# Cross-attention and a mixture of experts in one kernel: first six expert units laid into attention's last group

## What was changed

Seven experts' weights are loaded and split before attention ends instead of five. For that the two stacks of q and k, one for the even and one for the odd groups, get buffers of their own, and the weights are laid over them in steps: two over the buffers of the projections, two over the stack of the last group but one, three over the last group's. The low parts of the early weights are made on GpSimd and no longer on VectorE. The first batch's second norm, gating and combine weights come a group earlier. Six gate/up products and four down products lie inside attention's last group and its end; all six use the same pair of banks. The softmax sums of the last group come from TensorE alone (products with a vector of ones), without additions on GpSimd. In all batches the second norm's small steps go to GpSimd and its large one to ScalarE, and the logits' products take the high and low gate weights side by side (16 matmuls in place of 24). The output of a batch is copied out of its banks by two engines, and its two halves are stored from two buffers. Several hand-set times in attention are moved by fractions of a step.

```diff
-NEARLY = 5
+
+
+FIRST_W, SECOND_W, NEARLY = 2, 4, 7
+FIRST_UNITS = 6
...
+N_SMALL2 = 8 + 2 + 2 + 3 * 4 + 5
+N_LN1, N_LN2, N_GROWS, N_GATE = N_SMALL1 + 4, N_SMALL2 + 4, 3 + rsqrt_steps(1) + 3, 16
...
-        for a in range(2):
+        for a in range(2 if g < NG - 1 else 0):
             for i in range(3):
-                at(t + (2.7, 2.8, 5, 11.3, 14.6, 14.7)[3 * a + i], ("e_add", g, a, i))
-        at(t + 10.6, ("attend", g, 0))
+                at(t + (2.7, 2.8, 5.9, 11.2, 14.3, 15.8)[3 * a + i], ("e_add", g, a, i))
+        at(t + 10.8, ("attend", g, 0))
...
-    norm, gating = chain("ln2", N_LN2, 0), chain("gating", N_GATE, 0)
+
+    t = 16 * (NG - 3)
+    for i, s in enumerate(chain("ln2", N_LN2, 0)):
+        at(t + 1.3 + 0.4 * i, s)
     t = 16 * (NG - 2)
-    at(t + 8.4, ("second_starts",))
-    at(t + 9.6, ("early_w", 0))
-    at(t + 10.3, ("early_w", 1))
-    for i, s in enumerate(norm):
-        at(t + 4.9 + 0.3 * i, s)
+    at(t + 0.4, ("second_starts",))
+    at(t + 1.9, ("turn_x2", 0, 0))
+    at(t + 2.5, ("turn_x2", 0, 1))
+    at(t + 2.8, ("early_w", 0))
+    at(t + 8.6, ("early_w", 1))
+    for i, s in enumerate(chain("gating", N_GATE, 0)):
+        at(t + 6.3 + 0.4 * i, s)
+    at(t + 14.5, ("turn_c", 0), *[("load_c", m) for m in range(NC)])
     t = 16 * (NG - 1)
-    at(t, ("early_w", 2))
-    at(t + 1.8, ("turn_x2", 0, 0))
-    at(t + 3.6, ("turn_x2", 0, 1))
-    at(t + 6.1, ("early_w", 3))
+    at(t + 3.4, ("early_w", 2))
+    at(t + 5.6, ("early_w", 3))
     at(t + 14.8, ("early_w", 4))
-    for i, s in enumerate(gating):
-        at(t + 7.5 + 0.5 * i, s)
+    at(t + 19.6, ("early_w", 5))
+    at(t + 20.3, ("early_w", 6))
+    for i, s in enumerate(chain("ln2", N_LN2, 1)):
+        at(t + 16.5 + 0.4 * i, s)
+    at(t + 3.6, ("gate_up", 0), ("load_c", NC))
+    at(t + 7.4, ("gate_up", 1), ("load_c", 1 + NC))
+    at(t + 11.6, ("gate_up", 2), ("load_c", 2 + NC))
+    at(t + 17.2, ("gate_up", 3), ("load_c", 3 + NC))
+    at(t + 24.9, ("gate_up", 4), ("load_c", 4 + NC))
+    at(t + 27.2, ("gate_up", 5), ("load_c", 5 + NC))
+    at(t + 18.8, ("down", 0))
+    at(t + 21.2, ("down", 1))
+    at(t + 21.3, ("down", 2))
+    at(t + 27.2, ("down", 3))
+    at(t + 27.4, ("y", B - 1, 1, 0))
+    at(t + 31.1, ("y", B - 1, 1, 1), ("out_y", B - 1, 1, 0))
+    at(t + 33.9, ("out_y", B - 1, 1, 1), ("first_ends",))
     out.sort()
-    steps = [s for _, _, s in out]
-    for s in (("turn_r", NG - 1), ("norm_u", NG - 1), ("hi_u", NG - 1)):
-        steps.remove(s)
-    return steps + [("turn_c", 0), ("turn_r", NG - 1), ("norm_u", NG - 1), ("hi_u", NG - 1), ("y", B - 1, 1, 0),
-                    ("out_y", B - 1, 1, 0), ("y", B - 1, 1, 1), ("out_y", B - 1, 1, 1), ("first_ends",)]
+    return [s for _, _, s in out]
...
-    for n in range(len(TODO) + LAG):
+    for n in range(FIRST_UNITS, len(TODO) + LAG):
...
-                if e < 10:
-                    run(c, 3)
-                if e == 10:
-                    run(c)
-                    out.append(("turn_x2", b + 1, 0))
-                if e == 11:
-                    out.append(("turn_x2", b + 1, 1))
+                if e < 9:
+                    run(c, 4)
+                if e in (9, 10):
+                    out.append(("turn_x2", b + 1, e - 9))
...
+PAIR = [0 if n < FIRST_UNITS else (n - FIRST_UNITS + 1) % 2 for n in range(len(TODO))]
+PAIR_BEFORE = [max((m for m in range(n) if PAIR[m] == PAIR[n]), default=None) for n in range(len(TODO))]
...
+        half_at = nc.sbuf_base
+        QS, KS = [], []
+        for z in range(2):
+            QS.append(s1(f"q_stack{z}", [128, 4, S], F32R))
+            KS.append(s1(f"k_stack{z}", [128, 4, S], F32R))
+            if z == 0:
+                last_at = nc.sbuf_base
         late_at = nc.sbuf_base
...
+        assert place[0] + FIRST_W * 24 * D <= half_at, "these come where the projections' buffers were"
+        assert place[0] + SECOND_W * 24 * D <= last_at, "and these on the stacks of the last group but one"
+        assert place[0] + NEARLY * 24 * D <= late_at, "and these on the last group's"
+        WX = s2("weights2", [128, E + 1, 6 * D], F32R)
         YT = s2("yt", [128, 2, S])
-        OB = s2("ob", [128, 2, D])
+        OB = s2("ob", [128, 2, 2, D])
...
+        def place_free(e):
+
+            return sem("s_t"), 16 * NG - (16 if e < SECOND_W else 0)
...
+                    if g == NG - 1:
+                        ps = own_bank(step) if part == 0 else bank(sums_step(g))
+                        for k in (0, 1) if part == 0 else (2, 3):
+                            for i in range(4):
+                                ins = engine.matmul(ps[32 * i:32 * i + 32, :], ON[:, :],
+                                                    EB[:, SLOTS[8 * g + 4 * (i // 2) + k], i % 2, :], start=k == 0, stop=k == 3)
+                    elif part == 1:
...
-                    lp = own_bank(step)[:, 0:4 * E].rearrange("p (q e) -> p q e", q=4)
+                    lp = own_bank(step)[:, 0:8 * E].rearrange("p (q e) -> p q e", q=4)
                     for q in range(4):
                         tok = slice(128 * q, 128 * q + 128)
-                        ins = mms(lp[:, q, :], [y for k in range(2) for y in
-                                                hi3(X2h[:, b % 2, k, tok], X2l[:, b % 2, k, tok], GTh[:, k, :], GTl[:, k, :])])
+                        both = GT[:, :, :, :].rearrange("p k a e -> p k (a e)")
+                        engine.matmul(lp[:, q, :], X2h[:, b % 2, 0, tok], both[:, 0, :], start=True, stop=False)
+                        for k in range(2):
+                            engine.matmul(lp[:, q, 0:E], X2l[:, b % 2, k, tok], GT[:, k, 0, :], start=False, stop=False)
+                        ins = engine.matmul(lp[:, q, :], X2h[:, b % 2, 1, tok], both[:, 1, :], start=False, stop=True)
...
+                    if n == 0:
+                        pe.wait_ge(sem("max"), len(MAXES))
+                    before = PAIR_BEFORE[n]
                     for a in range(2):
-                        if n >= 2:
-                            pe.wait_ge(*((sem("silu"), n - 1) if a == 0 else (sem("hq"), n - 1)))
+                        if before is not None:
+                            pe.wait_ge(sem("silu" if a == 0 else "hq"), before + 1)
                         terms = [y for k in range(2) for y in
                                  hi3(GUh[:, e, a, k, :], GUl[:, e, a, k, :], X2h[:, z, k, :], X2l[:, z, k, :])]
-                        mms(GP[(2 * n + a) % 4], terms).then_inc(sem("gu"), 1)
+                        mms(GP[n][a], terms).then_inc(sem("gu"), 1)
...
+                    if e == 0:
+                        for z in range(2):
+                            for h in range(4):
+                                act.wait_ge(sem(f"stack{z}{h}"), 96 * B)
+                    if FIRST_W <= e < NEARLY:
+                        act.wait_ge(*place_free(e))
...
+                elif kind == "ln2" and step[2] >= N_SMALL2:
+                    _, b, i = step
+                    q = i - N_SMALL2
+                    act.wait_ge(sem("ln2"), N_SMALL2 * (b + 1))
+                    if b > 0:
+                        act.wait_ge(sem("x2_t"), 2 * b)
+                    else:
+                        act.wait_ge(sem("x_t"), 2 * B)
+                    copy(XM[:, q, :], X1[:, 4 * b + q, :], ACT.Identity, bias=NMR2[:, q:q + 1], scale=RS2[:, q:q + 1]).then_inc(
+                        sem("xm"), 1)
...
-                        copy(YT[:, :, :], YP[:, :, :]).then_inc(sem("yt"), 1)
+                        copy(YT[:, 0, :], YP[:, 0, :]).then_inc(sem("yt0"), 1)
...
-                elif kind == "early_w":
-                    e, i = step[1], W_AT[step[1]] - 1
-                    gh = GUh[:, e].rearrange("p a k h -> p (a k) h")
-                    gl = GUl[:, e].rearrange("p a k h -> p (a k) h")
-                    dve.wait_ge(sem("w_hi"), 2 * i + 1)
-                    engine.tensor_tensor(gl, WR[:, e % NR, 0:4, :], f32(gh), ALU.subtract).then_inc(sem("w_lo"), 1)
-                    dve.wait_ge(sem("w_hi"), 2 * i + 2)
-                    engine.tensor_tensor(DNl[:, e, :], WR[:, e % NR, 4:6, :].rearrange("p a b -> p (a b)"),
-                                         f32(DNh[:, e, :]), ALU.subtract).then_inc(sem("w_lo"), 1)
...
+                elif kind == "down":
+                    b, e = TODO[step[1]]
+                    if e == E:
+                        dve.wait_ge(sem("dn"), step[1] + 1)
+                        if b > 0:
+                            dve.wait_ge(sem("y_t"), 2 * b)
+                        engine.tensor_copy(YT[:, 1, :], YP[:, 1, :]).then_inc(sem("yt1"), 1)
                 elif kind == "store":
                     _, b, half = step
                     i = 2 * b + half
                     o = bank(step).rearrange("p (n d) -> p n d", n=2)
                     dve.wait_ge(sem("y_t"), i + 1)
-                    if i > 0:
-                        dve.wait_ge(sem("st_out"), 16 * i)
```

(117 more changed lines are left out.)

177 lines of the change are left out of this document (63 added, 114 removed).

## The computation

```python
x = x + cross_attention(ctx, layernorm(x), mask)      # 8 heads of 32
x = x + moe(layernorm(x))

# cross_attention: k, v from ctx (512 wide), q from the normed x, masked softmax,
#   concat([normed x, update]) @ W_out.T + b_out
# moe, for xf = the 4096 normed rows:
logits = l2norm(xf) @ l2norm(gate_w).T                # 16 experts
scores = sigmoid(logits)
topk_scores, topk_idx = top_k(scores, 8)
combine = one_hot(topk_idx) weighted by topk_scores / sum(topk_scores)
g, u = xf @ w_gate[e], xf @ w_up[e]                   # 256 -> 128, every expert for every row
y = sum over e of combine[:, e] * ((silu(g) * u) @ w_down[e])
y += (silu(xf @ sw_gate) * (xf @ sw_up)) @ sw_down    # the shared expert
```

## Baseline

| what | before |
|---|---|
| time, median of three runs | 1098.14 us (1098.1 to 1098.49) |
| the profiled execution's own time | 1096.98 us |
| its span in the profile | 1095.2 us |
| TensorE (PE) busy | 1031.6 us, 94% |
| VectorE (DVE) busy | 691.9 us, 63% |
| ScalarE (ACT) busy | 452.4 us, 41% |
| GpSimd (POOL) busy | 357.6 us, 33% |
| chain that ended last, TensorE's share | 85% |

### Its profile

The page is one execution under the profiler, slowest core; times in us unless marked ns, Lnnn a source line. Parts: engine busy times, 40 slices in busy tenths (PEclk is TensorE's granted clock), DMA queues, the critical chain, the costliest instruction groups (busy, mean ns, idle before and its releaser), DMA issues.

```text
span 1095.2 us, 14990 instructions
## 1 busy us (share of the span) xinstructions
PE 1031.6 (94%) x5238; PEld 789.6 (72%) x5238; DVE 691.9 (63%) x1627; ACT 452.4 (41%) x833; POOL 357.6 (33%) x199
## 2 busy tenths in 40 slices
PE   3779999999999996699899999999999999999997
PEld 2656777667766663377788888788888888888885
DVE  6867777777786568568456465465565565565453
ACT  2446566656567554434332323233322322332322
POOL 2368797979788774523200000000000000000000
PEclk9999999999999998799899999999999999999999
DMA  6443433434242232124122121121120120220320
GB/s 211 116 131 74 127 99 89 128 74 132 67 117 71 64 86 60 57 80 132 47 88 77 49 78 58 50 77 49 60 84 32 69 86 22 84 81 26 99 61 19
DMA packets 65610, 87.87 MB, mean 80 GB/s; under 512 B 10656, under 2 KB 31024, under 8 KB 65536
## 3 DMA queue, kind: packets, MB, share of 16 engines
q1 hardware_dynamic: 63936, 85.09, 26.8%
q10 hardware_dynamic: 1600, 1.84, 0.5%
HBM read 56.97 MB, written 4.46 MB: 56 GB/s over the span
## 4 chain that ended last, share of the span: by engine, by line
PE 85%; DVE 7%; ACT 3%; issue 1%; SPq 1%; POOL 1%; DMA 1%; DVEq 0%; ACTq 0%; POOLq 0%
PE ps L610 49%; PE pst L610 17%; PE ps L689 5%; PE ps L716 5%; PE pst L705 5%; PE ps L616 4%; PE ps L723 1%; DVE mx L1115 1%; ACT e_buf L809 1%; DVE qb L1249 1%; POOL e_sums L1303 1%; SPq L561 1%; DVE qb L1244 1%; SPq L496 1%; DVE weights L1163 1%
## 5 line engine op out<-in xcount | busy, mean ns | idle before, releaser
L610 PE MATMUL ps<-x_h,weights 128*128 128x512 f32 x1088 | 367.8, 399 | 0.8 <-DVE x L1108 0.8
L610 PEld LDWEIGHTS ps<-x_h,weights 128*128 128x128 f32 x1088 | 206.8, 190 | 51.0 <-DVE x L1108 1.0
L1115 DVE TENSOR_REDUCE mx<-ps 128x1 f32<-128x512 f32 x256 | 173.6, 685 | 90.9 <-PE ps L689 89.5
L610 PE MATMUL ps<-x_l,weights 128*128 128x512 f32 x544 | 216.0, 397 | 0.0
L809 ACT ACTIVATE hh<-qb 128x512 fp32r<-128x512 f32 x136 | 86.0, 633 | 302.6 <-DVE qb L1249 290.4
L610 PE MATMUL pst<-hh,weights 128*128 128x512 f32 x544 | 197.0, 404 | 0.0
L1244 DVE TENSOR_TENSOR qb<-ps,sg 128x512 f32<-128x512 f32 x136 | 94.0, 691 | 154.9 <-PE ps L610 150.5
L809 ACT ACTIVATE e_buf<-pst 128x512 f32<-128x512 f32 x256 | 149.1, 598 | 90.4 <-PE pst L705 88.5
L1303 POOL TENSOR_TENSOR e_sums<-e_sums,e_buf 128x1024 f32<-128x1024 f32 x64 | 154.3, 2411 | 11.3 <-ACT e_buf L809 4.6
L1251 DVE TENSOR_TENSOR hl<-qb,hh 128x512 fp32r<-128x512 f32 x136 | 94.3, 693 | 95.0 <-ACT hh L809 95.0
L809 ACT ACTIVATE sg<-ps 128x512 f32<-128x512 f32 x136 | 81.1, 596 | 108.5 <-PE ps L610 108.5
(11 more groups left out here) (147 smaller groups left out, 1376.9 us busy)
## 6 DMA issues: line engine op xcount, KB each, us to landing
cb<-combine_scratch SPq DMA_DIRECT2D x128, 256.0 KB, 3.2
q_stack<-q_h SPq DMA_DIRECT2D x128, 64.0 KB, 2.0
k_stack<-k_h SPq DMA_DIRECT2D x124, 64.0 KB, 2.0
ctx_raw<-in_ctxT SPq DMA_DIRECT2D x7, 1024.0 KB, 5.5
x<-in_x SPq DMA_DIRECT2D x8, 512.0 KB, 6.6
q_stack<-q_l SPq DMA_DIRECT2D x64, 64.0 KB, 2.0
out_x<-ob SPq DMA_DIRECT2D x16, 256.0 KB, 2.2
k_stack<-k_l SPq DMA_DIRECT2D x62, 64.0 KB, 2.0
```

What stands on the lines that cost most here:

```text
L610: ins = engine.matmul(dst, lhsT, rhs, start=start and n == 0, stop=stop and n == len(terms) - 1)
L1115: engine.tensor_reduce(MX[:, g % 2, h // 2, h % 2, q:q + 1], bank(step), AX.X, ALU.max).then_inc(sem("max"), 1)
```

## On the chip

Run time went down by 1.5%.

The changed kernel takes 1081.76 us (median of four runs, 1080.32 to 1083.14) against 1098.12 us of the kernel before: a ratio of 0.9849, with a 95% interval of 0.9836 to 0.9861. That is 16.4 us faster, within the range that was given and 10 us short of the forecast. The span of its profiled execution is 1078.1 us, 17.1 less than before.

A forecast was written before the change was run, and what follows sets the result against it. The prediction took TensorE as the bound, nine tenths busy or more nearly everywhere outside the hole. Gains of 20 us (hole), 4 (logits) and 2 (end) sum to 26 us, giving 1072 us, between 1060 and 1086.

The forecast's parts named there:

- The end: End of the kernel: the second store no longer waits behind the first's 2.18 us transfer, 2 us saved.
- The hole in TensorE's work at the end of attention: From attention to the experts: some 32 us of TensorE lost, 22 us of products moved in, 20 us won.
- ScalarE's and VectorE's share of the units: Attention's end: units share both engines with the last exponentials; with shared banks and waits, 20 of 32 us counted.
- The prediction's counter-case: Attention's last group: early units wait for weights split by slower GpSimd or gating weights, clock falls, 1103 us; slower 0.08.
- the slow side: Whole kernel: the outcome that the change makes it slower, chance 0.08, with 1103 us in the strongest case.
- The piece from 411 to 438 us: Slice at attention's end: about 12 of the some 32 us that TensorE loses there.
- The logits' term: Each batch's logits: 16 small products instead of 24, 64 fewer at about 0.1 us save 5 us, counted as 4.
- The second norm's steps on GpSimd: The norm moved to GpSimd: claimed to be off the path, with no time counted for it.

## Afterwards

### Why the prediction held in its range, and where its terms were wrong

The main cause of the 16.4 us is the shorter block of logit products in each batch of the experts. With that part alone put into the kernel before, it took 1088.23 us against 1099.05 on the same chip, 10.8 us less. The end of the kernel gave 2.6 us, and the move of six units into attention's last group, the change's chief part, next to nothing: with the units taken back behind attention the kernel took 1083.70 us, 1.9 more than with them, and the two intervals overlap. The time lay within the stated range by luck in part: two misses of opposite sign offset each other.

- **The hole in TensorE's work at the end of attention was read rightly; the part won from it was not.** The prediction counted 32 us of idle time and half clock there and 20 of it as won by moving 22 us of products in. The first batch's output came 4.5 us earlier. This is the step that failed: it priced TensorE's work and the hole, but not what the other engines must do before TensorE may go on. The prediction named ScalarE's and VectorE's share of the units and took it off as a round sum. One part of the hole, 7 us from 515 to 540 us, did close, but not by the units or the logits: it stays closed with the units taken back (25.00 us busy in 25) and open with the logits' part alone (21.65). There TensorE waited 2.9 us before for the second batch's normed rows, and does not in the changed kernel, where that batch's norm comes earlier; no run takes this part alone.
- **The first thing that was missed is an order, not a size.** The loads of the early weights were placed ahead of the last group's copies into the q and k stacks in the DMA queue, and ScalarE's step for expert 0's weights, which waits for all stacks, ahead of the exponentials. ScalarE stood for 8.5 us and TensorE for 7.0; the clock fell to half in that wait (granted clock 0.50, the 1.2 GHz level) and stayed there for some 13 us of work behind it. With that one step moved 5.7 steps later (a group of attention has 16) the kernel took 1072.33 us, although the loads still stood ahead of the copies: it is the step's place in ScalarE's order that counts. Without the early units the same move gave about as much (1083.70 to 1074.60 us), so the wait does not belong to the units. The prediction's counter-case, attention's last group held up by early weights, was the right kind; it came true in part, on ScalarE and not by slower splitting on GpSimd (TensorE shows no wait for weights from 395 to 560 us), and the prediction put it on the slow side only, not into its sum.
- **The second is the table load.** Units between exponentials make ScalarE change its table: 8 loads of 1283 ns in place of 2. With Tanh in place of SiLU in the first four units, which gives other values and shows only the time, no load stands between them, the kernel has 2 loads again, and it took 1073.70 us, 8 less. The Trainium skill, page "ScalarE: Activation LUTs", section "Table sets: the hidden batching unit", lists tanh in the set of exp and advises to batch calls by set; the trace agrees on Tanh, since the first four units show no load then. In the changed kernel one activation ended at 459.15 us, the load ran from 459.16, and the next activation started at 460.46, so a change costs 1.3 us of ScalarE's time. The Trainium skill, page "ScalarE: Activation LUTs", section "What ACT_TABLE_LOAD costs", gives about 1283 ns for a load and about 2.66 us for a switch with a drain; the trace agrees on the load and shows no time for a drain, so the measured 1.3 us counts here.
- **With both removed the first output came about as early as forecast, but the units are worth less than half of that.** With the weights later and Tanh in four units the kernel took 1066.26 us, and the first batch's output came 18.3 us earlier than before. With the weights later and no early units it took 1074.60 us, and that output came 9.6 us earlier. So the units' 22 us of moved work give 8.3 us where no table load stands between them; the rest of the 18.3 us comes from parts that no run separates (the weights, norm and gating earlier, the sums on TensorE alone). Part of the reason is where the units lie. The piece from 411 to 438 us, 12 of the 32 us that were counted, has none: the first begins at 442.7 us in the changed kernel and at 436.0 us with both waits gone. Four of the six gate/up products of the changed kernel begin at 468.4 us or later, where the kernel before was nearly full (24.21 us of work in the 25 from 465 to 490 us, at a clock of 0.97).
- **The logits' term was too small, and that made up for part of the miss.** The prediction had 4 us for 64 fewer small products; its own price of about 0.1 us makes that 6.4 us, not the 5 that it wrote and cut to 4. Measured, a small product takes 0.11 us, and eight fewer are worth 0.89 us in each batch, 5.3 us in the six between the first output and the last batch. The rest was not foreseen at all: in the trace of the kernel before, right behind the block of 24 small products, three of six batches ran for a while at half clock (a mean of 0.57 over 4 us in two of them), 1.55 us lost each (77.69 us a batch against 76.14). With 16 products each of these batches took some 75.24 us at full clock, in the changed kernel as in the kernel before with that part alone. From the first to the last output copy it is 517.3 to 517.4 us in all seven kernels traced with 16 products, against 527.3 before.
- **The end was sized rightly.** By the two traces, two buffers for the stores and two engines for the last copy saved 2.6 us; 2 were forecast. Before, the last addition stood 2.30 us for the first half's store; that wait is gone. No run took this part alone. The second norm's steps on GpSimd cost nothing in the batches: TensorE is busy in 75.25 of 75.25 us of a batch with them.

The sum of 26 us was thus 20 + 4 + 2, and the span shows 4.5 + 10.0 + 2.6. The total came within the range because one term was over-rated by 15 us and another under-rated by 6.

Open: why three blocks of 24 small products were followed by half clock and three were not, and why none of 16 was in these batches. The experiment shows that the new block (16 products, half of them 32 columns wide) takes the loss away, not what decides it. Open, too, how much of the first stretch could be won by units placed earlier: no run tried it.

### What to carry to other kernels

A hole in the busiest engine is not filled just by moving work there; follow what each moved step waits for on the other engines, and look above all for a step that must wait for a transfer and stands in one engine's order ahead of work that others need. When two activation functions are interleaved, count the table changes as ScalarE's time, on the path of whatever waits for its next result. And when a trace has several parts with the same work, lay marks of the same step side by side: four numbers told at once that the gain lay where it was not looked for.

### What the runs showed of the hardware that was not expected

TensorE's clock fell to half without a gap in its work that the profile shows, in three of six batches. In the kernel before, the window with the 24 small logit products of one of them is full, at a clock of 1.00:

```profile
681.60:684.40 2.80, 2.80 (x26) 2.80 (x25) 1.88 (x3) 0.63 (x1) 0.00 (x0) 1.00 0.00 0
```

From 684.4 to 688.4 us, right behind it, the mean clock is 0.57. The small products keep the engine busy by the profile, and yet the clock behaved as behind a pause. In the pause of 7.0 us in the changed kernel it fell to 0.50, and it stayed there for some 13 us behind the pause, though TensorE was busy in 12.16 of them, with the 16 small logit products of the first batch among its work.
